# Value products one slot behind the transposition, and squares about each channel's own mean

### What is the reference?

```python
# layer 0
qkv = xt @ Wp.T + bp                       # xt: 1024 tokens x 256 channels
attn = softmax(einsum('bihd,bjhd->bijh', q, k) * 64 ** -0.5, axis=2)
x = (einsum('bijh,bjhd->bihd', attn, v) @ Wo.T + bo) + xt
# layer 1
h = group_norm(x, norm_w, norm_b)          # 8 groups of 32 channels
q, k, v = split(einsum('oc,bchw->bohw', qkv_w, h), 3)
attn = softmax(einsum('bnc,bcm->bnm', q, k) * 256 ** -0.5, axis=-1)
x = x + einsum('oc,bchw->bohw', proj_w, attn @ v) + proj_b
```

### Which lines change?

In a slot TensorE did value products (of the tile two slots back), transposition, filler, score. It now does transposition, value products (of the tile one slot back), filler, score; ScalarE takes the upper words of the transposition before the lower half of a finished unit's result, and VectorE takes a finished unit's result after the lower words in every case. The squares for the group norm are taken about each channel's own mean (`nmean`), in slots 16 and 17 and ahead of a filler's upper word, and `spread_about_group` adds 1024 times the squared distance between that mean and the group's. The second image's channels are split in slots 23 and 30 instead of 21 and 27, and its first head's output in 33 instead of 32.

```diff
--- before.py
+++ after.py
@@ -43,7 +43,7 @@
 Q_SCALE = D ** -0.5
 L1_SCALE = C ** -0.5
 LEAD = 6
-LAG = 2
+LAG = 1
 
 END = B - 1
 EARLY = ()
@@ -74,12 +74,12 @@
 
 
 PRO_FILL = {0: "w0", 1: "w1", 2: "K0", 3: "Q0", 4: "w2", 5: "w3", 6: "w4", 7: "w5", 9: "Va", 10: "Vb", 13: "Q1", 15: "K1"}
-PRO_DO = {1: ["x0", "x1"], 3: ["q0"], 12: ["VS"], 21: ["y0"], 27: ["y1"], 32: ["O0"]}
+PRO_DO = {1: ["x0", "x1"], 3: ["q0"], 12: ["VS"], 23: ["y0"], 30: ["y1"], 33: ["O0"]}
 NEXT_FILL = {0: "K0", 1: "Q0", 7: "Va", 9: "Vb", 11: "K1", 17: "Q1"}
 THIS_FILL = {15: "W0", 16: "W1", 24: "g0", 25: "g1", 27: "va", 30: "vb"}
-THIS_DO = {10: ["O1a"], 14: ["O1b"], 17: ["s0", "s1"], 18: ["m0", "h0", "m1", "h1"]}
+THIS_DO = {10: ["O1a"], 14: ["O1b"], 16: ["s0"], 17: ["s1"], 18: ["m0", "h0", "m1", "h1"]}
 END_FILL = {15: "W0", 16: "W1", 17: "G1", 19: "G2", 24: "g0", 25: "g1", 26: "va", 28: "vb"}
-END_DO = {2: ["O0"], 10: ["O1a"], 14: ["O1b"], 17: ["s0", "s1"], 19: ["m0", "h0", "m1", "h1"]}
+END_DO = {2: ["O0"], 10: ["O1a"], 14: ["O1b"], 16: ["s0"], 17: ["s1"], 19: ["m0", "h0", "m1", "h1"]}
 END_GAPS = (2, 10)
 
 
@@ -111,7 +111,7 @@
 
     put(0, PRO_FILL, PRO_DO, 0)
     slots[11].stat = ("bo", 0)
-    for s in (21, 27):
+    for s in (23, 30):
         slots[s].do = [(slots[s].do[0][0], 1)]
     for n, start in enumerate(starts):
         put(start, NEXT_FILL, {1: ["q0"], 15: ["VS"]}, n + 1)
@@ -219,6 +219,9 @@
     "split_lo": tasks("x1", "y0", "y1", "O0", "O1a", "O1b", "h0", "h1"),
     "v3_lo": tasks("VS"),
     "h_done": tasks("m0", "m1"),
+    "mean_done": [f for f in fills_in_order() if f[0][0] == "W"],
+    "shift_done": [(n, i) for n in range(B) for i in range(2)],
+    "spread_done": list(range(B)),
     "stats_done": tasks("s0", "s1"),
     "stat_full": [sl.stat for sl in SLOTS if sl.stat],
     "stat_taken": [sl.stat for sl in SLOTS if sl.stat],
@@ -291,6 +294,8 @@
         rden_row = sb("rden_row", [P, HALF])
         ident = rden_row[:, 0:P]
         csum = sb("csum", [P, CC])
+        nmean = sb("nmean", [P, CC])
+        shift = sb("shift", [P, CC])
         ngm = sb("ngm", [P, CC])
         spread = sb("spread", [P, CC])
         varp = sb("varp", [P, CC])
@@ -326,6 +331,7 @@
         pool_hi = S["pool_hi"]
         stat_full, stat_taken = S["stat_full"], S["stat_taken"]
         stats_done, affine_done = S["stats_done"], S["affine_done"]
+        mean_done, shift_done, spread_done = S["mean_done"], S["shift_done"], S["spread_done"]
         thi_done, tlo_done = sem("thi_done"), sem("tlo_done")
         chain, ident_made = sem("chain"), sem("ident_made")
         x_loaded, resid_loaded = sem("x_loaded"), sem("resid_loaded")
@@ -644,7 +650,7 @@
                     pe.wait_ge(lo_done, at("lo_done", ("W1", n)))
                     last = products(dst[:, 0:CC], [(gmean[:, :], csum[:, :])])
                 elif name == "G2":
-                    pe.wait_ge(stats_done, at("stats_done", ("s1", n)))
+                    pe.wait_ge(spread_done, at("spread_done", n))
                     last = products(dst[:, 0:CC], [(gmean[:, :], spread[:, :])])
                 elif name[0] == "g":
                     def normed(cc, j):
@@ -746,12 +752,12 @@
             for s, sl in enumerate(SLOTS):
                 if sl.fill and sl.early:
                     filler(sl.fill)
-                if value_tile(s):
-                    values(value_tile(s))
                 if sl.tile:
                     transposes(sl.tile)
                 if sl.stat and sl.stat[0] != "G2":
                     stat(sl.stat)
+                if value_tile(s):
+                    values(value_tile(s))
                 if sl.fill and not sl.early:
                     filler(sl.fill)
                 if sl.score:
@@ -858,10 +864,10 @@
                 elif name in ("s0", "s1"):
 
                     m = int(name[1])
-                    stat_wait(act, "G1", n)
+                    act.wait_ge(mean_done, at("mean_done", (f"W{m}", n)))
                     if m == 1:
                         act.wait_ge(stats_done, at("stats_done", ("s0", n)))
-                    nc.scalar.activation(o_f[:, 1, :], resid_of(n)[:, m, :], ACT.Square, bias=ngm[:, m:m + 1],
+                    nc.scalar.activation(o_f[:, 1, :], resid_of(n)[:, m, :], ACT.Square, bias=nmean[:, m:m + 1],
                                          accum_out=spread[:, m:m + 1]).then_inc(stats_done, 1)
 
             def take_lower(u):
@@ -886,8 +892,6 @@
                         exponent(softmax_tile(s))
                     if sl.fill[0] not in NO_HI:
                         fill_hi(sl.fill)
-                if finished(s):
-                    take_lower(finished(s))
                 if sl.tile:
                     for u, jt in jts(sl.tile):
 
@@ -896,13 +900,19 @@
                         if i > 4:
                             act.wait_ge(pv_done, i - 4)
                         upper(pt_hi[:, jt % 4, :], tbank[jt % 2][:, :]).then_inc(thi_done, 1)
+                if finished(s):
+                    take_lower(finished(s))
                 if not sl.early:
                     if softmax_tile(s):
                         exponent(softmax_tile(s))
+                    for key in sl.do:
+                        if key[0] in ("s0", "s1"):
+                            task(key)
                     if sl.fill and sl.fill[0] not in NO_HI:
                         fill_hi(sl.fill)
                 for key in sl.do:
-                    task(key)
+                    if key[0] not in ("s0", "s1"):
+                        task(key)
 
         def dve_program(dve):
 
@@ -960,6 +970,11 @@
                     last = nc.vector.scalar_tensor_tensor(r[:, m, :], src[:, :], vecs[:, 0, m:m + 1],
                                                           r[:, m, :], ALU.add, ALU.add,
                                                           accum_out=csum[:, m:m + 1])
+                    last.then_inc(lo_done, 1)
+                    dve.wait_ge(lo_done, at("lo_done", key))
+                    nc.vector.tensor_scalar(nmean[:, m:m + 1], csum[:, m:m + 1], -1.0 / HW, None,
+                                            ALU.mult).then_inc(mean_done, 1)
+                    return
                 elif name == "G1":
                     last = nc.vector.tensor_scalar(ngm[:, :], src[:, 0:CC], -1.0, None, ALU.mult)
                 elif name == "G2":
@@ -974,6 +989,18 @@
                     last = lower(vl[:, jt, :], src[:, :].rearrange("p (j c) -> p j c", c=C), vh[:, jt, :])
                 last.then_inc(lo_done, 1)
 
+            def spread_about_group(n):
+
+                stat_wait(dve, "G1", n)
+                dve.wait_ge(mean_done, at("mean_done", ("W1", n)))
+                nc.vector.tensor_tensor(shift[:, :], ngm[:, :], nmean[:, :], ALU.subtract).then_inc(shift_done, 1)
+                dve.wait_ge(shift_done, at("shift_done", (n, 0)))
+                nc.vector.scalar_tensor_tensor(shift[:, :], shift[:, :], float(HW), shift[:, :],
+                                               ALU.mult, ALU.mult).then_inc(shift_done, 1)
+                dve.wait_ge(shift_done, at("shift_done", (n, 1)))
+                dve.wait_ge(stats_done, at("stats_done", ("s1", n)))
+                nc.vector.tensor_tensor(spread[:, :], spread[:, :], shift[:, :], ALU.add).then_inc(spread_done, 1)
+
             def take_stat(key):
                 name, n = key
                 src = acc[0 if name == "G2" else 1]
@@ -1039,10 +1066,7 @@
                     reciprocal(tile)
                 if sl.early:
                     fill_lo(sl.fill)
-                u, then = finished(s), value_tile(s + 1) if s + 1 < len(SLOTS) else None
-                urgent = u and (u[0] == "L" or then and then[0][0] == "L")
-                if urgent:
-                    take_result(u)
+                u = finished(s)
                 if sl.stat and sl.stat[0] != "G2":
                     take_stat(sl.stat)
                 if sl.tile:
@@ -1051,14 +1075,14 @@
                         i = at("t_full", (v, jt))
                         dve.wait_ge(thi_done, i)
                         lower(pt_lo[:, jt % 4, :], tbank[jt % 2][:, :], pt_hi[:, jt % 4, :]).then_inc(tlo_done, 1)
-                        if u and not urgent and k == TAKE_AFTER:
-                            take_result(u)
-                elif u and not urgent:
+                if u:
                     take_result(u)
                 if sl.fill and not sl.early:
                     fill_lo(sl.fill)
                 for key in sl.do:
                     task(key)
+                    if key[0] == "s1":
+                        spread_about_group(key[1])
                 for tile in norm_tiles(s, True):
                     reciprocal(tile)
                 if sl.stat and sl.stat[0] == "G2":
```

### What does the profiler show before the change?

How to read it: one execution, slowest core, us unless ns; L and a number is a source line. 1 busy time by engine, 2 the same in 40 slices (tenths; PEclk the granted TensorE clock), 3 DMA queues, 4 the chain that set the end, 5 groups by cost and what they waited for, 6 DMA issues and landing times.

```text
span 2757.4 us, 40884 instructions
## 1 busy us (share of the span) xinstructions
PE 2708.2 (98%) x15476; PEld 2260.9 (82%) x15476; DVE 1946.4 (71%) x2714; ACT 1773.7 (64%) x3083; POOL 799.7 (29%) x584
## 2 busy tenths in 40 slices
PE   6899999999999999999999999999999999999999
PEld 5688888888888888888888888888888888888887
DVE  4786776767768677685767768677686776767854
ACT  4775765756667576675766757566575766756843
POOL 1223233231323313223142232313333233231242
PEclk9999999999999999999999999999999999999999
DMA  3230322303122031221312213022130312303110
GB/s 90 57 65 22 69 43 49 68 20 75 30 66 51 20 77 28 66 52 22 83 18 68 51 37 72 21 61 52 49 62 25 70 36 50 66 20 77 22 27 24
DMA packets 121844, 135.05 MB, mean 49 GB/s; under 512 B 79664, under 2 KB 81712, under 8 KB 121648
## 3 DMA queue, kind: packets, MB, share of 16 engines
q1 hardware_dynamic: 121648, 132.44, 22.0%
HBM read 52.44 MB, written 17.04 MB: 25 GB/s over the span
## 4 chain that ended last, share of the span: by engine, by line
PE 83%; DVE 10%; ACT 4%; DMA 2%; issue 1%; SPq 0%; POOL 0%; DVEq 0%; ACTq 0%; POOLq 0%
PE ring L514 46%; PE acc L514 13%; PE tbank L700 12%; PE acc L731 6%; PE acc L733 6%; DVE pt_lo L912 4%; DVE negmax L1019 2%; ACT q_st L766 1%; DVE o_f L1006 1%; ACT pt_hi L766 1%; DMA rden_rows<-rden 1%; DVE k_ll L915 1%; DVE x_stage L915 1%; ACT k_hh L766 1%; DVE o_f L915 1%
## 5 line engine op out<-in xcount | busy, mean ns | idle before, releaser
L766 ACT ACTIVATE pt_hi<-tbank 128x512 fp32r<-128x512 f32 x1280 | 701.4, 596 | 580.5 <-PE tbank L700 568.9
L912 DVE TENSOR_TENSOR pt_lo<-tbank,pt_hi 128x512 fp32r<-128x512 f32 x1280 | 821.4, 683 | 264.7 <-ACT pt_hi L766 264.0
L1019 DVE TENSOR_REDUCE negmax<-ring 128x1 f32<-128x1024 f32 x640 | 776.4, 1213 | 107.4 <-PE ring L514 106.7
L775 ACT ACTIVATE probs<-ring,negmax 128x1024 f32<-128x1024 f32 x640 | 716.4, 1119 | 91.9 <-DVE negmax L1019 86.8
L700 PEld LDWEIGHTS tbank<-ident_word,probs_word 128*128 128x128 f32 x5120 | 507.5, 139 | 130.9 <-DVE pt_lo L912 41.4
L700 PE MATMUL tbank<-ident_word,probs_word 128*128 128x128 f32 x5120 | 536.8, 244 | 17.3 <-DVE pt_lo L912 13.4
L514 PE MATMUL ring<-k_hh,q_st 128*128 128x512 f32 x1024 | 430.4, 420 | 8.8 <-DMA k_ll<-k_ll 2.6
L514 PE MATMUL ring<-k_ll,q_st 128*128 128x512 f32 x1024 | 401.9, 393 | 0.0
L733 PE MATMUL acc<-pt_lo,v_st 128*128 128x512 f32 x1024 | 401.5, 392 | 0.0
L731 PE MATMUL acc<-pt_hi,v_st 128*128 128x512 f32 x1024 | 401.0, 392 | 0.0
L1100 POOL TENSOR_TENSOR probs<-probs,rden 128x1024 f32<-128x1024 f32 x128 | 242.4, 1894 | 443.6 <-DVE rden L1033 443.6
(11 more groups left out here) (169 smaller groups left out, 3833.8 us busy)
## 6 DMA issues: line engine op xcount, KB each, us to landing
k_hh<-k_hh SPq DMA_DIRECT2D x96, 256.0 KB, 3.6
k_ll<-k_ll SPq DMA_DIRECT2D x96, 256.0 KB, 4.6
x_stage<-in_x_dram SPq DMA_DIRECT2D x31, 512.0 KB, 4.4
resid<-in_x_dram SPq DMA_DIRECT2D x30, 512.0 KB, 6.0
out_dram<-resid SPq DMA_DIRECT2D x60, 256.0 KB, 2.6
q_st<-x_stage SPq DMA_DIRECT2D x32, 256.0 KB, 3.6
rden_row<-rden_rows SPq DMA_DIRECT2D x64, 128.0 KB, 3.7
rden_rows<-rden SPq DMA_DIRECT2D x256, 1.0 KB
```

Of the source, the lines that this page charges most:

```text
L766: return nc.scalar.activation(dst, src, ACT.Identity, **kw)
L775: nc.scalar.activation(probs[:, b, :], ring[ring_buffer(tile)][:, :], ACT.Exp, bias=negmax[:, b:b + 1], accum_out=den[:, b:b + 1]).then_in ...
L912: return nc.vector.tensor_tensor(dst, src, hi.bitcast(F32), ALU.subtract)
L1019: nc.vector.tensor_reduce(negmax[:, b:b + 1], ring[ring_buffer(tile)][:, :], axis=AX.X, op=ALU.max, negate=True).then_inc(max_done, 1)
```

### How fast was the old version?

| | |
|---|---|
| time, median of 3 runs | 2762.79 us (2762.14 to 2765.07) |
| profiled execution | 2759.16 us, span 2757.4 us |
| TensorE busy | 2708.2 us, 98% |
| VectorE busy | 1946.4 us, 71% |
| ScalarE busy | 1773.7 us, 64% |
| GpSimd busy | 799.7 us, 29% |
| granted TensorE clock, mean | 0.998 |
| chain that ended last | PE 83%, DVE 10%, ACT 4%, DMA 2% |

### What happened to the run time?

New time over old: 1.0323, so slower.

The changed kernel takes 2853.68 us (median of 4 runs, 2852.42 to 2855.63), the kernel before beside it 2763.93 us: 1.0323 times the time, with a 95% interval of 1.031 to 1.0336. It is 90 us slower. The profiled execution has a span of 2850.7 us where the kernel before had 2757.4 us.

What follows compares the result with a forecast made beforehand. It took VectorE's in-order chain behind each filler, met by TensorE's order, as the bound. Filler waits 4.2 us, squares' gain 0.7, other costs 1.5: 5 us an image, 15 images, 75 us less overlap, 2825 us (2740 to 2875).

Steps and rivals of the forecast that it cites:

- Plain head slots cannot make up a loss: Plain head slots: VectorE's 2.6 us is as long as TensorE's slot of some 2.5 us, so lost time stays lost.
- The chain behind a filler's end is 5.0 us: Behind a filler: upper word 1.13 us, lower word 1.30, maximum and lower words 2.6, before the second-next transposition can finish.
- About 0.85 us behind each of five filler groups: New TensorE wait behind fillers at slots 0-1, 7, 9, 11 and 15-17: about 0.85 us each, 4.2 us an image.
- Slot 17: Filler group 15-17 loses 0.85 us; small VectorE operations and the statistic wait cost 1.5 us; moved squares gain 0.7 us.
- The sum, 75 us, less some overlap: 62 us: Whole kernel: 5 us an image over 15 images, 75 us, less some overlap, giving 2825 us.
- The way to the other side: Earlier transposition lets VectorE regain 0.3 us in some 20 slots an image, squares unblock ScalarE: 2715 us; faster 0.26.

### Why was the prediction right, and where a size was off?

The main cause: the value products moved from behind the filler (a projection put in between the tiles' work) and the score to before them, so that each filler ends 0.9 us later after its transposition (3.75 us instead of 2.85 for the filler of slot 11). The chain of ScalarE and VectorE behind the filler is as long as ever (4.76 us, 4.77 before), and TensorE, which used to spend part of that time on the value products, now waits. With the order changed alone the kernel took 1.033 times the time before, as the whole change did (1.0323); with the filler ahead of the values in four slots an image (7, 9, 11 and 17), and nothing else taken back, it took 1.0073. So the place of the filler accounts for about three quarters of the loss. Part of this is a second wait, 1.05 us of an image's 5.4: in slot 17 the first value product, with the filler behind it, waited until VectorE had taken the group statistic out of its buffer. Most of the rest lies in slots 1 to 3, behind the fillers of slots 0 and 1; that it has the same cause is argued and not shown.

- *Plain head slots cannot make up a loss, as VectorE's work in one (2.6 us) is as long as TensorE's.* Held: the plain slots 4 and 5, behind the loss in slots 1 to 3, took 5.12 us after as before, so nothing came back there. The reason holds for TensorE alone: its own work in such a slot is 2.55 us (transposition 0.64, values 0.99, score 0.92), but in the chain behind a filler VectorE's maximum and lower words took 2.32 us and not 2.6.
- *The chain behind a filler's end is 5.0 us.* Held: 4.76 us after, upper word 1.13, lower word 1.28, then maximum 1.13 and two lower words 1.19. VectorE takes its work in order: the score behind slot 11's filler had its last matmul start at 1049.52, the filler's lower word ran from 1050.19, and only then, at 1051.39, began the maximum of that score. The Trainium skill's page "PSUM — Partial Sum Buffer", section "Engine vs sequencer instructions", says that VectorE's and ScalarE's queues are strictly first in, first out; the trace agrees.
- *About 0.85 us behind each of five filler groups.* Held in the sum: slots 1-3, 6-8, 9-10 and 11-12 lost 1.16, 0.58, 0.92 and 0.89 us, 3.55 us where 3.4 were forecast for these four; the single groups miss it by up to 0.31 us. Where the long scores of the second layer follow, nothing was lost, as forecast.
- *Slot 17: 0.85 us for the filler, 1.5 us for small operations and a wait for the group statistic, 0.7 us won by the squares.* The sum held (1.65 forecast, 1.76 measured in slots 16 to 20), the split did not. The wait for the group statistic (the sums over a group of channels, for the group norm) was 1.05 us an image. The squares and their small operations put into the kernel before, with the order as it was, brought 0.2 us an image and 0.17% of the whole time; with the squares alone undone in the changed kernel, the loss was the same within the uncertainty. The gain of 0.7 us was over-sized, and so was the cost set against it.
- *The sum, 75 us, less some overlap: 62 us.* This step failed in size. The images between the first and the last alone gave 76.7 us, 5.4 us each instead of 5.0. No overlap took anything off: the losses of the groups, 3.55 and 1.76 us, add up with 0.2 us in slots 13 to 15 to the 5.4 us of an image and a little more. The program's last part, which has head slots with fillers too, added 9.2 us, for which only one image's share had been counted. The start added 7.4 us, for which there was no term; it went with a lower granted clock there, and with the order alone changed it was 0.4 us. So the measured 90 us lie above the 62 forecast, within the range.
- *The way to the other side: VectorE regains the idle time between maximum and lower words, 0.3 us in some 20 slots.* The idle time did go: 264.7 us before lower words became 15.9 us. It was worth nothing. Idle before the maxima rose by 205 us, and the plain slots 4 and 5 kept their 2.56 us each: that is as long as TensorE's own work in them.

A shorter maximum tests the same step from another side. With the maximum right behind a filler taken over 512 instead of 1024 columns, the changed kernel took 1.0164 times the time before instead of 1.0323. This saved 0.54 us of VectorE's time in five head slots of an image, and those five slots fell by 0.53 or 0.54 us each. Halving the columns does not halve the time, 681 ns instead of 1218. The Trainium skill's page "VectorE: DVE Perf Modes", section "The TRN2 errata — SBUF-src ops pay a fixed extra latency per instruction", gives (N + 151) / 0.96 ns for adding two fp32 tensors, 691 ns at 512 columns, so a fixed part as well. Here a lower word of 512 columns, a subtraction of two such tensors, took 679 ns, which agrees within 2%.

### What carries over to other kernels?

Work that needs nothing new (here the value products) is better placed behind the instruction that starts another engine's long chain than ahead of it: it then fills the wait for that chain. This holds only where nothing waits for that work in turn: with every filler ahead of the value products the kernel was the slowest of all (2875.9 us), as ScalarE then waited for a finished unit's value products ahead of its exponentials. When the order on one engine changes, look for the stretch between the start of such a chain and the place that needs its end, and count what is left in it. Idle time that vanishes from one row of an engine may come back in another; the length of the slots tells, not the idle time.

### What did the runs show of the hardware?

TensorE's clock fell after a pause, in the changed kernel with every filler put ahead of the value products. The view by windows around slots 16 and 17 of one image (window, us, busy times, granted clock, DMA share, GB/s):

```profile
1070.00:1076.50 6.50, 4.58 (x25) 3.48 (x25) 3.65 (x8) 3.04 (x6) 1.28 (x1) 1.00 0.12 15
1076.50:1079.90 3.40, 3.40 (x12) 2.82 (x11) 2.08 (x4) 3.19 (x6) 0.00 (x0) 0.50 0.33 39
1080.00:1090.00 10.00, 9.71 (x58) 8.09 (x57) 7.41 (x13) 6.37 (x11) 2.73 (x6) 1.00 0.25 54
```

TensorE had waited 1.9 us for a score's buffer (1072.96 to 1074.86 in that kernel's chain of waits); from 1076.5 us the granted clock was half of full speed, 1.2 GHz, for 3.4 us, although the engine was busy again, and the filler of slot 17 took 4.26 us for its twelve matmuls instead of about 2.8. In 10 of 14 images slot 17 was 7.0 to 7.1 us long, in the other four 5.5 us, by the transpositions' starts. The wait in slot 16 was the same 1.9 us in all 14; the clock fell behind it in those ten alone (in one of the other four it was 1.00 from 723.2 to 735 us). In the changed kernel, whose waits in an image are about 1 us and less, the windows around slot 17 keep the full clock:

```profile
1062.00:1075.00 13.00, 11.95 (x64) 10.03 (x63) 8.87 (x16) 8.06 (x16) 1.30 (x1) 1.00 0.27 53
```

So behind a wait of 1.9 us came, in ten cases of fourteen, a slot 1.6 us longer, which is part of why this kernel was the slowest. That the wait brings the fall is not shown by itself, and what tells the ten images from the four was not tried.
